# A Perceiver block on one core: the order of row work, copies and exponentials in the second cross attention

**Profile.** How to read it: one execution, slowest core, us unless ns; L and a number is a source line. 1 busy time by engine, 2 the same in 40 slices (tenths; PEclk the granted TensorE clock), 3 DMA queues, 4 the chain that set the end, 5 groups by cost and what they waited for, 6 DMA issues and landing times.

```text
span 2300.4 us, 38097 instructions
## 1 busy us (share of the span) xinstructions
PE 2143.7 (93%) x15104; PEld 1796.9 (78%) x15104; DVE 1536.9 (67%) x3214; ACT 859.9 (37%) x1704; POOL 603.4 (26%) x508
## 2 busy tenths in 40 slices
PE   6999999999999999999979899999999989989899
PEld 5988988888888888988856667676776767667778
DVE  6877667676676776767667766666776676657442
ACT  2334343443433434335432434333433434334220
POOL 5334123342223431322232322222222112120000
PEclk8999999999999999999989999999999999999999
DMA  6110101101011001011232222213121211221243
GB/s 220 38 38 20 37 20 37 38 20 37 19 38 37 31 26 32 25 38 40 83 92 74 56 74 58 72 56 92 56 92 56 81 57 47 74 74 37 69 144 128
DMA packets 95792, 135.88 MB, mean 59 GB/s; under 512 B 7361, under 2 KB 81025, under 8 KB 95617
## 3 DMA queue, kind: packets, MB, share of 16 engines
q1 hardware_dynamic: 95040, 132.91, 18.9%
q10 hardware_dynamic: 576, 0.54, 0.1%
HBM read 132.26 MB, written 1.18 MB: 58 GB/s over the span
## 4 chain that ended last, share of the span: by engine, by line
PE 77%; DVE 15%; ACT 4%; issue 3%; ACTq 0%; DVEq 0%
PE bank L1811 14%; PE bank L1838 14%; PE bank L2139 11%; PE bank L1821 5%; PE bank L2082 4%; PE bank L2100 3%; PE bank L1784 2%; PE bank L2118 2%; DVE few L1370 2%; DVE ctx_buf L1183 2%; PE bank L2181 2%; PE bank L2166 1%; PE bank L1850 1%; PE bank L1857 1%; PE bank L2443 1%
## 5 line engine op out<-in xcount | busy, mean ns | idle before, releaser
L589 ACT ACTIVATE probT_high<-bank 128x512 fp32r<-128x512 f32 x256 | 139.2, 596 | 452.5 <-PE bank L1821 452.5
L1838 PE MATMUL bank<-probT_high,ctx_high 128*128 128x256 f32 x1024 | 296.1, 289 | 1.7 <-DVE probT_low L982 1.6
L1838 PE MATMUL bank<-probT_high,ctx_low 128*128 128x256 f32 x1024 | 288.5, 282 | 0.0
L1838 PE MATMUL bank<-probT_low,ctx_high 128*128 128x256 f32 x1024 | 288.5, 282 | 0.0
L2139 PE MATMUL bank<-probT,ctx_buf 128*128 128x256 f32 x1024 | 248.9, 399 | 32.4 <-ACT sm L784 21.6
L2139 PEld LDWEIGHTS bank<-probT,ctx_buf 128*128 128x128 f32 x1024 | 202.8, 201 | 71.0 <-ACT sm L784 24.1
L447 POOL TENSOR_TENSOR ctx_high<-ctx_raw,ones 128x512 fp32r<-128x512 f32 x64 | 72.7, 1136 | 705.9 <-DVE stats_c L900 705.9
L514 POOL TENSOR_TENSOR ctxT_low<-xn,ctxT_high 128x512 fp32r<-128x512 f32 x64 | 80.2, 1283 | 541.7 <-ACT ctxT_high L690 541.7
L1811 PE MATMUL bank<-ctxT_high,qp_high 128*128 128x512 f32 x512 | 213.8, 418 | 5.2 <-DVE qp_low L928 5.2
L715 ACT ACTIVATE prob<-bank,few 128x512 f32<-128x512 f32 x128 | 86.8, 683 | 335.8 <-DVE few L1378 335.8
L962 DVE TENSOR_REDUCE mx<-bank 128x1 f32<-128x1024 f32 x128 | 156.3, 1221 | 76.7 <-PE bank L1811 76.4
(11 more groups left out here) (335 smaller groups left out, 4473.9 us busy)
## 6 DMA issues: line engine op xcount, KB each, us to landing
ctxT_raw<-in_ctx_T SPq DMA_DIRECT2D x16, 1024.0 KB, 5.1
ctx_raw<-in_ctx SPq DMA_DIRECT2D x16, 1024.0 KB, 5.7
xn<-in_ctx_T SPq DMA_DIRECT2D x16, 1024.0 KB, 5.2
big<-stats_rows SPq DMA_DIRECT2D x64, 256.0 KB, 5.8
ctx_buf<-in_ctx SPq DMA_DIRECT2D x16, 1024.0 KB, 5.5
big<-in_L_attn_Wq SPq DMA_DIRECT2D x8, 1024.0 KB, 5.1
big<-in_L_ffn_W SPq DMA_DIRECT2D x8, 1024.0 KB, 7.8
big<-in_L_attn_Wpost SPq DMA_DIRECT2D x7, 1024.0 KB, 5.4
```

Of the source, the lines that this page charges most:

```text
L589: act.activation(k.probT1[0][:, hf * 4:(hf + 1) * 4, pr * P:(pr + 1) * P], TP[hf].rearrange("p (c q) -> p c q", c=4), ACT.Copy).then_inc(k ...
L1838: m = pe.matmul(U[:, kk * 2 * P:(kk + 1) * 2 * P], k.ctx_hl[b][a][:, c, kk * P:(kk + 1) * P], k.probT1[p][:, c, :], start=c == 0 and a + p ...
```

**Starting point.**

| what | value |
|---|---|
| median of 3 runs | 2299.91 us (2294.4 to 2300.7) |
| the profiled execution | 2301.7 us, its span 2300.4 us |
| TensorE (PE) busy | 2143.7 us, 93% |
| VectorE (DVE) busy | 1536.9 us, 67% |
| ScalarE (ACT) busy | 859.9 us, 37% |
| GpSimd (POOL) busy | 603.4 us, 26% |
| mean granted TensorE clock | 0.976 |
| from 1230 to 2080 us (850 us of attention 4) | PE busy 773.1, DVE 581.1, ACT 319.0, POOL 206.9 us; clock 0.96 |
| ScalarE, one copy of 128 x 256 there (`u`, line 728) | 383 ns |

**Task.**

```python
# attention 4: latents look at the context and at themselves
xn = layer_norm(ctx) * gamma_x + beta_x            # 16 x 1024 x 256
ln = layer_norm(layer_norm(x)) * gamma_l + beta_l  # 16 x 64 x 256
q = ln @ Wq                                        # 8 heads of 64
k, v = split(concat([xn, ln]) @ Wkv)               # rope on the context's keys
x = x + (softmax(q k^T / 8) v) @ Wo
# attention 5, on the normed latents (16 heads of 64)
X = layer_norm(x)
A = gelu(softmax(X Wq (X Wk)^T / 8) (X Wv))
x = x + X + A @ Wpost
```

**Modification.** The first pass over the context's rows moves from VectorE (`rows_normed4`, a subtract and a multiply) to ScalarE (`rows_normed`, one activation with scale and bias; VectorE turns the mean into the bias once). The second half of a batch's rows is normalized at the batch's second step instead of its first. On VectorE the scaling of the rows and other row work stand ahead of the transposes' copies, and `outputs4` moves to the next step. On TensorE the values' products stand ahead of the next scores. On ScalarE the gelu (`averages5`) and the copies of the keys (`keys5`) stand ahead of the exponentials. One semaphore is renamed and shared.

```diff
 # ScalarE
+    def rows_normed(b, half):
+        act.wait_ge(k.d_ctx[b % 2], 16 * (B // 2 + b // 2 + 1))
+        act.wait_ge(k.v4_stats, 3)
+        for c in range(half * KC // 2, (half + 1) * KC // 2):
+            at, row = b * KC + c, k.ctx_buf[b % 2][:, c, :]
+            m = act.activation(row, row, ACT.Identity, bias=k.mean_c[:, at:at + 1], scale=k.rstd_c[:, at:at + 1])
+        m.then_inc(k.a_rows, 1)
...
+            if t >= 2 and n == 0:
+                averages5(t - 2)
+            if t and n == 4:
+                keys5(t - 1)
             exponentials4(q)
             if n % 4 == 2 and b + 1 < B:
                 context_columns(b + 1)
...
-            if t >= 2 and n == 0:
-                averages5(t - 2)
...
-            if t and n == 4:
-                keys5(t - 1)
...
+            if q == 0:
+                rows_normed(0, 0)
+            if n % 4 == 1:
+                rows_normed(b, 1)
+            if n % 4 == 3 and b + 1 < B:
+                rows_normed(b + 1, 0)
             if q >= 2:
                 rescaled(q // 2 - 1, n % 2)
             transposed4(q)
 # VectorE
         dve.tensor_copy(k.statsT4, QP[:, 0:2 * P].rearrange("p (n c) -> p n c", n=2)).then_inc(k.v4_stats, 1)
+        dve.scalar_tensor_tensor(k.mean_c[:, :], k.mean_c[:, :], -1.0, k.rstd_c[:, :], ALU.mult, ALU.mult).then_inc(k.v4_stats, 1)
...
     def rows_scaled4(b):
-        dve.wait_ge(own.sem, own.n)
         for half in range(2):
+            dve.wait_ge(k.a_rows, 8 * T + 2 * b + half + 1)
             part = k.ctx_buf[b % 2][:, half * KC // 2:(half + 1) * KC // 2, :]
...
             peak4(q)
+            if t and n == 2:
+                outputs4(t - 1)
...
-            transposed4(q)
             if t < T - 1 and n == 0:
                 latents4_first(t + 1)
-            if q == 0:
-                rows_normed4(0, 0)
-            if m_ == 0:
-                rows_normed4(b, 1)
             if m_ == 1:
                 rows_scaled4(b)
-            if m_ == 3 and b + 1 < B:
-                rows_normed4(b + 1, 0)
...
             if t and n == 2:
                 rows_normed5(t - 1)
                 residual5(t - 1)
+            if t == 0 and n == 7:
+                rows_normed(k.xs3[:, :], T - 1, 2)
+
+            transposed4(q)
             if q >= 3 and n % 2 == 1:
                 values4(q // 2 - 1)
-            if t and n == 1:
-                outputs4(t - 1)
-            if t == 0 and n == 7:
-                rows_normed(k.xs3[:, :], T - 1, 2)
 # TensorE
             transposed4(q)
+            if q >= 3 and n % 2 == 1:
+                values4(q // 2 - 1)
             if q + 1 < 8 * T:
                 scores4(q + 1)
-            if q >= 3 and n % 2 == 1:
-                values4(q // 2 - 1)
             if t and n == 1:
                 outputs4(t - 1)
```

More of the change, by code:

```diff
@@ L82, in semaphores @@
                                                   "x", "stats"))
-    k.a1_qhigh, k.a1_exp, k.a1_PThigh = (signal("a1_" + n) for n in ("qhigh", "exp", "PThigh"))
+    k.a1_exp, k.a1_PThigh = (signal("a1_" + n) for n in ("exp", "PThigh"))
+    k.a_rows = signal("a_rows")
     k.g_cT, k.g1_rows, k.v1_bias = signal("g_cT"), signal("g1_rows"), signal("v1_bias")
@@ L574, in query_high @@
         act.activation(k.qp1[q % 2][0][:, :, :], QP.rearrange("p (k n) -> p k n", k=KD),
-                       ACT.Copy).then_inc(k.a1_qhigh, 1)
+                       ACT.Copy).then_inc(k.a_rows, 1)
     def exponentials(q, pr):
@@ L925, in query_low @@
     def query_low(q):
-        dve.wait_ge(k.a1_qhigh, q + 1)
+        dve.wait_ge(k.a_rows, q + 1)
         high, low = k.qp1[q % 2]
```

**Estimate beforehand.** It took TensorE as the bound where the change acts: 47.6 us of waits plus 15 us of clock, minus 7 us added, gave 56 us, so 2300 - 56 = 2244 us; range 2226 to 2272 us.

**Effect.** The kernel now needs 3.2% less time.

The changed kernel takes 2226.11 us (median of 4 runs, 2223.71 to 2227.93), the kernel before 2300.3 us. The ratio is 0.968, with a 95% interval of 0.9655 to 0.9703: about 74 us less. The profiled execution has a span of 2222.4 us, 78.0 us under that of before. Two lines of its page: the span, and the busy time of each engine.

The account below looks back on a forecast made before the run.

Parts of the forecast that it names:

- the gelu wait: First step of a tile: TensorE waits 3.6 us, six times, for the gelu behind the exponentials; 21.6 us should go.
- the key wait: Fifth step of a tile: values' products wait 3.4 us, six times, for ScalarE's key copies; 20.2 us should go.
- the wait for the averages: TensorE's wait ahead of the output product: 5.8 us should go, with the values' products ahead of the scores.
- the clock: TensorE's lowered clock behind gaps: about 1.6 us lost per key gap, 10 us for six, plus 5 us for gelu gaps.
- the shorter gelu gaps: TensorE's gaps at the gelu waits, first step of a tile: 5 us of lost clock put on them.
- the scaling ahead of the copies: Sixth step: VectorE's row scaling, 2.34 us, delays the small copy; TensorE loses 0.5 us, eight times, 4 us added.
- VectorE's idle time: Where the scaling was to fall at steps other than the sixth; no cost was put on it there.
- the rescaling behind ScalarE's rows: ScalarE's 128 new rows mostly fit its idle time; 3 us taken off where they delay the rescaling.
- VectorE's saved rows: Row work taken off VectorE: said not to be on the path, so no gain was counted for it.
- The other side: Slower case: ScalarE's second half of rows late for scaling, some 6 us at 16 steps, 2333 us; chance 0.04.
- the 0.4 us put down: Time expected for each of ScalarE's 128 new rows, roughly 0.4 us.

**Why the prediction was right in its direction and short in its size.**

The main cause of the measured 74 us is ScalarE's order: with the gelu and the key copies put ahead of the exponentials, and nothing else changed, the kernel took 2230.2 us instead of 2301.9 us (ratio 0.969, the full change 0.968 with an overlapping interval). TensorE no longer stands still for the gelu (21.6 us over six tiles) or for the key copies (21.4 us over seven), and no longer works at half rate behind these waits.

The prediction said 2244 us and a range of 2226 to 2272 us; the measured 2226.1 us lies at its lower edge, and two of the four runs lie below it: that the range held is luck. The direction and the main mechanism were right, and the size was short by 18 us. Point by point:

- It said that the gelu wait and the key wait go, 41.8 us, because the exponentials are wanted only after the context average. That held: neither wait is in the profile after, and at the first step of one tile the exponentials began at 1629.1 us while the average ran until 1633.4 us.
- It said that the wait for the averages, 5.8 us, goes, by the values' products ahead of the scores. 0.5 us of it stayed; with that order of TensorE alone, 3.0 us stayed.
- It did not count a wait of 6.3 us in seven times, at the fourth step of a tile, for VectorE's transposed rows of the other attention. That is gone too. It stays in full where ScalarE's order alone is changed, so the rest of the change took it away.
- It gave the clock 15 us: 1.6 us for each of six key waits, and 5 us for "the shorter gelu gaps". This is the step that failed, by its size. TensorE's busy time for the same products fell by 26.5 us. The gelu waits are not the shorter ones: by the prediction's own figures they are 3.6 us against 3.4 us for the key waits. One of them is 2.48 us, the other five 3.66 to 4.02 us, and behind such a wait of 3.73 us the granted clock was 0.51 and 16 products took 6.58 us where they take 3.61 us at 1.00. With the gelu alone ahead, the first steps gave back 35.9 us, 14.3 us more than the waits, where the prediction had 5. Of the six, only the wait of 2.48 us left the clock at 1.00. With the key copies ahead as well, the fifth steps gave back 34.1 us, 12.7 us more than their 21.4 us of waits, where the prediction had 10.
- That the clock's part is separate from the waiting was shown by filling the waits with useless products that fit: the kernel took 2276.4 us against 2294.5 us (ratio 0.993) with TensorE doing more. The Trainium skill says, in "TensorE: Matmul & The Clock Gate", under "What's actually happening", that "the default state is throttled, and activity releases the throttle". The traces agree: 0.51 behind 3.73 us of standing still, 1.00 behind 3.5 us of filling.
- It took off 4 us for the scaling ahead of the copies, at the sixth step of a tile, and nothing for the other row work that moved ahead of them. The copies cost TensorE 8.2 us in 15 waits. The sixth step has seven of 0.35 us. Most of the rest stands at the third step, where the norm and the residual of the other attention now come first: six of some 0.57 us and one of 1.76 us. At the second step, where the scaling was to fall into VectorE's idle time, it did but for one wait of 0.57 us. The 3 us for the rescaling behind ScalarE's rows measured 2.7 us.
- It said that VectorE's saved rows are not on the path. With ScalarE's order changed this fits, since that order alone has nearly the whole gain. In the kernel before it is wrong: with the whole change except ScalarE's order the kernel still took 2253.7 us (ratio 0.979), as earlier peaks brought earlier exponentials and an earlier gelu, and the gelu wait fell from 3.6 to 0.8 us. The trace of before shows the rows on that path. At the five first steps with gelu waits of 3.66 to 4.02 us, the four row operations ahead of VectorE's peaks took 4.5 to 5.5 us; at the one with 2.48 us they took 1.36 us. The same waits were reached from both sides, so 72 us (ScalarE's order alone) and 48 us (all the rest) made 74 us together. TensorE's new order alone gave about 11 us (ratio 0.995); what gave the rest of the 48 us was not separated by a run.
- The other side, in which ScalarE's rows come too late for the scaling, did not occur: a piece of 128 x 256 took 66.3 / 128 = 0.52 us of ScalarE's time, more than the 0.4 us put down, and VectorE did not stand idle ahead of any of its 32 scalings.

**What to carry to other kernels.**

Where one engine holds the end, list its waits and ask of each which instruction of the releasing engine could run earlier: two moved calls on an engine that was 37% busy gave nearly all of this gain. Price a wait of TensorE with the rows behind it as well, at the clock they were granted, and over all the times it occurs, not in one tile. And measure each part alone: parts that shorten the same wait from two sides don't add up.

**What the runs showed of the hardware.**

The fall of the clock behind a wait is not fixed by the wait's length. With TensorE's new order alone put into the kernel before, the values' products behind a key wait of 3.06 us took 3.70 us, and behind one of 3.07 us 5.40 us. The windows of the two, in that order:

```profile
1472.74:1476.40 3.66, 3.66 (x9) 1.75 (x10) 0.00 (x0) 0.00 (x0) 0.00 (x0) 1.00 0.00 0
1715.15:1720.50 5.35, 5.35 (x9) 2.33 (x10) 0.00 (x0) 0.00 (x0) 0.00 (x0) 0.68 0.00 0
```

With ScalarE's order put back in the changed kernel, a wait of 2.13 us was followed by products of 5.38 us; behind waits of 0.7 to 0.9 us products kept their time. So a kernel that stands still for 2 to 4 us in many places pays a varying sum.

Operations of VectorE stretch beside GpSimd. In the same kernel, four row operations of 128 x 256 took 1.36 us together in one tile and 4.42 us beside three additions of GpSimd in the next. Small operations do so too (start us, us, engine, line):

```profile
1648.25 1.26 POOL L503 TENSOR_TENSOR xn<-xn,big 128x512 f32<-128x512 f32 x1
...
1648.90 0.63 DVE L1372 TENSOR_TENSOR few<-few 128x2 f32<-128x2 f32 x1
...
1649.56 1.32 DVE L1375 TENSOR_SCALAR few<-few 64x2 f32<-64x2 f32 x2
...
1649.59 1.27 POOL L505 TENSOR_TENSOR xn<-xn,big 128x512 f32<-128x512 f32 x1
```

The two operations on 64 x 2 elements took 1.32 us together, where they take 0.34 us at the first step of a tile of after, and end within 0.02 us of GpSimd's addition (1649.59 + 1.27 = 1650.86 us). The Trainium skill says, in "SBUF — State Buffer", under "SBUF: two separate sides", that the pair of ports that the two share is an exclusive lock and no split of bandwidth. This trace agrees: the operation of 128 x 2 elements and the second of 64 x 2 end within 0.02 us of a GpSimd addition's end (1649.53 and 1649.51 us, 1650.88 and 1650.86 us).
